# Recurrent attention and gated FFN on eight cores: another order of loads at the start and around the output stage

## The edit

SyncE loads two small constants and then x; the other constants come behind, and GpSimd holds its weight loads back until x3 (then x5) has landed. ScalarE issues the loads of x chunks 6 to 15 itself, behind the LayerNorm operation that frees the buffer. The output stage takes the chunks in the order 8 to 15, 0 to 7, the order in which y is finished; y for its first eight chunks, g for its first four and six chunks of the next batch's x are loaded in the last round of the main stage, and GpSimd no longer waits there for its stores. Residual buffers are eight instead of four, with semaphores apart for g and x. Wq and Wk parts 0 to 3 of batch 1 are loaded in the output stage's second half and 4 to 7 behind it. The memory layout is rearranged to fit.

```diff
@@ -224,27 +224,31 @@
 
         assert self.at <= 40 * 1024
         self.at = 0
-        self.xf = [carve(D, F32) for _ in range(4)]
+        self.xf = [carve(D, F32) for _ in range(8)]
+        self.tf = [carve(D, F32) for _ in range(2)]
+        self.wc_sb = carve(8 * D, BF16)
+        self.at = 40 * 1024
+        self.wv_sb = carve(8 * D, BF16)
         self.yf = [carve(8 * 512, BF16) for _ in range(2)]
         self.gf = [carve(D, BF16) for _ in range(4)]
-        assert self.at == 40 * 1024
-        self.wc_sb = carve(8 * D, BF16)
+        assert self.at <= 84736
+        self.at = 84736
+        self.wqk_sb = [carve(2 * D, BF16) for _ in range(8)]
+        x_at = self.at
         self.xin = [carve(D, F32) for _ in range(6)]
-        self.xt = [carve(D, BF16) for _ in range(2)]
-        self.bn = carve(4 * 12, F32)
-        self.mv = [carve(8, F32) for _ in range(2)]
-        self.rstd = [carve(4, F32) for _ in range(2)]
-        self.nmr = [carve(4, F32) for _ in range(2)]
-        self.at = 85 * 1024
-        self.wqk_sb = [carve(2 * D, BF16) for _ in range(8)]
-        self.wv_sb = carve(8 * D, BF16)
         self.xn = carve(8 * L, BF16)
         self.q_st = [carve(L // 2, BF16) for _ in range(2)]
         self.qt_st = [carve(L // 2, BF16) for _ in range(2)]
         self.k_st = [carve(L // 2, BF16) for _ in range(2)]
         self.kt_st = [carve(L // 2, BF16) for _ in range(2)]
         self.v_st = [carve(D, BF16) for _ in range(3)]
-        self.tf = [carve(D, F32) for _ in range(2)]
+        self.bn = carve(4 * 12, F32)
+        self.mv = [carve(8, F32) for _ in range(2)]
+        self.rstd = [carve(4, F32) for _ in range(2)]
+        self.nmr = [carve(4, F32) for _ in range(2)]
+        self.xt = [carve(D, BF16) for _ in range(1)]
+        self.at = 80 * 1024
+        self.xt.append(carve(D, BF16))
 
         self.at = 0
         self.qd = [carve(L, BF16) for _ in range(2)]
...
@@ -326,7 +332,10 @@
         s = self.sem
         g.memset(self.zero_sb, 0.0).then_inc(s["su_p"], 1)
         g.memset(self.Call, 0.0).then_inc(s["su_p"], 1)
+        g.wait_ge(s["x3"], 16)
         for p in range(8):
+            if p == 1:
+                g.wait_ge(s["x5"], 16)
             g.dma_start(out=self.wqk_sb[p], in_=self.wqkT[p]).then_inc(s["wp%d" % p], 16)
         g.dma_start(out=self.wv_sb, in_=self.wvT).then_inc(s["wv"], 16)
         for b in range(NB):
...
@@ -347,7 +356,8 @@
         for lc in range(NCH):
             it = b * NCH + lc
             g.wait_ge(s["sx"], it + 1)
-            g.tensor_tensor(out=self.xf[lc % 4], in0=self.tf[lc % 2], in1=self.xf[lc % 4],
+            g.wait_ge(s["fx%d" % (lc % 8)], 16 * (2 * b + lc // 8 + 1))
+            g.tensor_tensor(out=self.xf[lc % 8], in0=self.tf[lc % 2], in1=self.xf[lc % 8],
                             op=ALU.add).then_inc(s["xo"], 1)
 
     def pool_gu(self, g, u):
...
@@ -405,10 +415,6 @@
                         g.dma_start(out=self.yD[b, hh // 2, 64 * (hh % 2):64 * (hh % 2) + 64, t0:t0 + 512],
                                     in_=self.y_st[jp][64 * half:64 * half + 64, :]).then_inc(s["yo%d" % jp], 16)
                 self.pool_ffn(g, b, i, hs)
-        for jp in range(2):
-            g.wait_ge(s["yo%d" % jp], 32 * (b + 1) * H)
-        for j in range(2):
-            g.wait_ge(s["go%d" % j], 16 * 16 * (b + 1))
 
     def ewt_at(self, n, q):
 
...
@@ -459,27 +465,23 @@
 
     def sp_program(self, sy):
         s = self.sem
-        for dst, src in ((self.id_sb, self.c_id), (self.half_sb, self.c_half), (self.hm_sb, self.c_hm), (self.hu_sb, self.c_hu),
-                         (self.wm0_sb, self.c_wm0), (self.wm_sb, self.c_wm), (self.tw_col, self.tm_col),
-                         (self.tmr_sb, self.tm_row), (self.idc_sb, self.idec_c), (self.idr_sb, self.idec_r),
-                         (self.mdr_sb, self.mdec_r), (self.pw_sb, self.c_pw), (self.bd_sb, self.c_bd)):
+        for dst, src in ((self.id_sb, self.c_id), (self.tmr_sb, self.tm_row)):
             sy.dma_start(out=dst, in_=src).then_inc(s["const"], 16)
         for lc in range(6):
             self.sp_x(sy, 0, lc)
         for b in range(NB):
             if b == 0:
-                for lc in range(6, 14):
-                    self.sp_x(sy, 0, lc)
+                self.sp_late(sy)
                 self.sp_xn(sy, 0, 0)
             else:
                 self.sp_out(sy, b - 1)
                 sy.dma_start(out=self.wv_sb, in_=self.scr_v).then_inc(s["wvr"], 16)
+                for p in range(4, 8):
+                    self.sp_wqk(sy, p)
             for p in range(16):
                 half, w = p // 8, 16 * b + p
                 j = p % 2
                 cols = slice(1024 * half, 1024 * half + 1024)
-                if p < 2:
-                    self.sp_x(sy, b, 14 + p)
                 sy.wait_ge(s["qe"], w + 1)
                 sy.dma_start(out=self.qD[b, p % 8][:, cols], in_=self.q_st[j]).then_inc(s["sq%d" % j], 16)
                 sy.dma_start(out=self.qtD[b, p % 8][:, cols], in_=self.qt_st[j]).then_inc(s["sq%d" % j], 16)
...
@@ -520,14 +522,22 @@
             self.sp_main(sy, b)
             self.barrier(sy, 2 * b + 1)
         self.sp_out(sy, NB - 1)
-        for k in range(4):
-            sy.wait_ge(s["fo%d" % k], 16 * 4 * NB)
+        for k in range(8):
+            sy.wait_ge(s["fo%d" % k], 32 * NB)
+
+    def sp_late(self, sy):
+        s = self.sem
+        for dst, src in ((self.half_sb, self.c_half), (self.hm_sb, self.c_hm), (self.hu_sb, self.c_hu),
+                         (self.wm0_sb, self.c_wm0), (self.wm_sb, self.c_wm), (self.tw_col, self.tm_col),
+                         (self.idc_sb, self.idec_c), (self.idr_sb, self.idec_r),
+                         (self.mdr_sb, self.mdec_r), (self.pw_sb, self.c_pw), (self.bd_sb, self.c_bd)):
+            sy.dma_start(out=dst, in_=src).then_inc(s["cl"], 16)
+
+    def sp_wqk(self, sy, p):
+        sy.dma_start(out=self.wqk_sb[p], in_=self.scr_qk[p]).then_inc(self.sem["wr%d" % p], 16)
 
     def sp_x(self, sy, b, lc):
         s = self.sem
-        it = b * NCH + lc
-        if lc >= 6:
-            sy.wait_ge(s["lnx"], it - 5)
         sy.dma_start(out=self.xin[lc % 6],
                      in_=self.x[b, lc * 128:lc * 128 + 128, :]).then_inc(s["x%d" % (lc % 6)], 16)
 
...
@@ -535,58 +545,64 @@
 
         return b * len(range(lc % 6, NCH, 6)) + lc // 6 + 1
 
-    def sp_xf(self, sy, b, lc):
-        s = self.sem
-        if lc >= 4:
-            sy.wait_ge(s["fo%d" % (lc % 4)], 16 * (4 * b + lc // 4))
-        sy.dma_start(out=self.xf[lc % 4], in_=self.x[b, lc * 128:lc * 128 + 128, :]).then_inc(s["fx%d" % (lc % 4)], 16)
-
-    def sp_gf(self, sy, b, lc):
-        s = self.sem
-        if lc >= 4:
-            sy.wait_ge(s["sx"], b * NCH + lc - 3)
-        sy.dma_start(out=self.gf[lc % 4], in_=self.gD[b, lc * 128:lc * 128 + 128, :]).then_inc(s["fx%d" % (lc % 4)], 16)
-
-    def sp_yf(self, sy, b, q):
-        s = self.sem
-        if q >= 2:
-            sy.wait_ge(s["s"], b * NCH + 4 * (q - 1))
-        sy.dma_start(out=self.yf[q % 2].rearrange("p (c m) -> p c m", c=8),
+    def sp_xf(self, sy, b, u):
+
+        s = self.sem
+        lc = self.out_chunk(u)
+        if u >= 8:
+            sy.wait_ge(s["fo%d" % (u % 8)], 16 * (2 * b + u // 8))
+        sy.dma_start(out=self.xf[u % 8], in_=self.x[b, lc * 128:lc * 128 + 128, :]).then_inc(s["fx%d" % (u % 8)], 16)
+
+    def sp_gf(self, sy, b, u):
+        s = self.sem
+        lc = self.out_chunk(u)
+        if u >= 4:
+            sy.wait_ge(s["sx"], b * NCH + u - 3)
+        if u == 4:
+            for j in range(2):
+                sy.wait_ge(s["go%d" % j], 16 * 16 * (b + 1))
+        sy.dma_start(out=self.gf[u % 4], in_=self.gD[b, lc * 128:lc * 128 + 128, :]).then_inc(s["fg%d" % (u % 4)], 16)
+
+    def out_chunk(self, u):
+
+        return (u + 8) % 16
+
+    def sp_yf(self, sy, b, k):
+        s = self.sem
+        q = (k + 2) % 4
+        if k >= 2:
+            sy.wait_ge(s["s"], b * NCH + 4 * (k - 1))
+        if k == 2:
+            sy.wait_ge(s["yo0"], 32 * (b + 1) * H)
+        sy.dma_start(out=self.yf[k % 2].rearrange("p (c m) -> p c m", c=8),
                      in_=self.yD[b].rearrange("c p m -> p c m")[:, :, 512 * q:512 * q + 512]
-                     ).then_inc(s["fy%d" % (q % 2)], 16)
-
-    def sp_ostore(self, sy, b, lc):
-        s = self.sem
-        sy.wait_ge(s["xo"], b * NCH + lc + 1)
-        sy.dma_start(out=self.out[b, lc * 128:lc * 128 + 128, :], in_=self.xf[lc % 4]).then_inc(s["fo%d" % (lc % 4)], 16)
+                     ).then_inc(s["fy%d" % (k % 2)], 16)
+
+    def sp_ostore(self, sy, b, u):
+        s = self.sem
+        lc = self.out_chunk(u)
+        sy.wait_ge(s["xo"], b * NCH + u + 1)
+        sy.dma_start(out=self.out[b, lc * 128:lc * 128 + 128, :], in_=self.xf[u % 8]).then_inc(s["fo%d" % (u % 8)], 16)
 
     def sp_out(self, sy, b):
         s = self.sem
         nxt = b + 1 if b + 1 < NB else None
-        self.sp_yf(sy, b, 0)
```

(89 more changed lines are left out.)

## The program it belongs to

```python
xn = _layernorm(x)                                  # x: (16, 2048, 1024) float32
# attention: q, k, v = xn @ Wq.T, xn @ Wk.T, xn @ Wv.T, 16 heads of 64
scores = einsum('bhnm', q, k) / 8, causal
out_t = softmax(scores within the same or the previous segment of 64) @ v
att   = softmax(scores)
pcs   = (att.reshape(b, H, r, seg, L) * exp(index_decays)).sum(-2)
w     = exclusive scan over r: carry * mega + pcs;  w = w / (w.sum(-1) + 1e-5)
kv    = einsum('bhrs,bshd,bshe->brhde', w, k, v)
y     = tw * out_t + (1 - tw) * einsum('brlhd,brhde->bhrle', q, kv)
s     = y @ Wc.T
# FFN on the same xn
g = silu(down(silu(xn @ gate.T) * (xn @ up.T)))     # hidden size 3072, int weights / 127
return x + s * g
```

## The kernel as it stood

| | before |
|---|---|
| median of 3 runs | 2711.93 us (2708.98 to 2712.12) |
| the profiled execution | 2714.77 us, span of the slowest core 2713.2 us |
| spans of the eight cores | 2692.0 to 2713.2 us |
| TensorE busy | 2348.6 us (87%) |
| VectorE / ScalarE / GpSimd busy | 60% / 49% / 15% |
| DMA | 407.05 MB, mean 150 GB/s |
| granted TensorE clock, slowest core | 0.956 |

### Profiler output for the unedited kernel

How to read it: one execution, slowest core, us unless ns; L and a number is a source line. 1 busy time by engine, 2 the same in 40 slices (tenths; PEclk the granted TensorE clock), 3 DMA queues, 4 the chain that set the end, 5 groups by cost and what they waited for, 6 DMA issues and landing times.

```text
span 2713.2 us, 53678 instructions; the slowest of 8 cores (2692.0 to 2713.2 us)
## 1 busy us (share of the span) xinstructions
PE 2348.6 (87%) x17760; PEld 1006.7 (37%) x17760; DVE 1635.1 (60%) x2919; ACT 1337.8 (49%) x3235; POOL 409.3 (15%) x407
## 2 busy tenths in 40 slices
PE   0898699799999999997659978999999999999867
PEld 0443233333344333333224433344333333443323
DVE  1533588478767767883334217766786787677612
ACT  1324566466656655662103236655665666566400
POOL 1000111211111111111230001112111111111105
PEclk9999799899999999998879988999999999999978
DMA  8666997644335434325596454344434433453238
GB/s 168 198 209 154 215 221 170 166 136 121 108 116 161 128 119 147 115 66 148 190 313 206 152 155 125 117 128 150 133 106 131 135 116 106 128 156 108 73 112 294
DMA packets 167980, 407.05 MB, mean 150 GB/s; under 512 B 50976, under 2 KB 73760, under 8 KB 166048
## 3 DMA queue, kind: packets, MB, share of 16 engines
q1 hardware_dynamic: 149232, 357.45, 43.2%
q0 software_dynamic: 18480, 46.15, 9.2%
HBM read 323.85 MB, written 109.05 MB: 160 GB/s over the span
## 4 chain that ended last, share of the span: by engine, by line
PE 52%; DVE 18%; issue 11%; DMA 11%; ACT 6%; POOLq 1%; POOL 1%; DVEq 1%; SPq 0%; ACTq 0%
PE ps_xy L1607 12%; PE ps_xy L1628 12%; DVE nm L1132 6%; PE ps_s L1353 5%; DVE pool L1227 5%; DMA pool<-x 3%; PE ps_xy L1353 3%; PE ps_s L1368 3%; DMA pool<-scr_wd 2%; ACT pool L842 2%; PE ps_pm L1493 2%; PE ps_s L1463 2%; DMA out<-pool 2%; PE ps_s L1450 2%; PE ps_pm L1543 2%
## 5 line engine op out<-in xcount | busy, mean ns | idle before, releaser
L1607 PE MATMUL ps_xy<-pool 128*128 128x512 bf16 x3072 | 795.3, 383 | 34.4 <-DVE pool L1242 21.8
L853 ACT ACTIVATE pool<-ps_s,nm 128x1024 bf16<-128x1024 f32 (+4 forms) x480 | 478.6, 997 | 417.9 <-DVE nm L1132 414.5
L1132 DVE TENSOR_REDUCE nm<-ps_s 128x1 f32<-128x1024 f32 (+4 forms) x480 | 510.7, 1064 | 166.4 <-PE ps_s L1468 148.1
L1628 PE MATMUL ps_xy<-pool 128*128 128x512 bf16 x1536 | 381.4, 388 | 57.4 <-DMA pool<-scr_wd 29.1
L1227 DVE TENSOR_TENSOR pool<-pool 128x1024 bf16<-128x1024 bf16 (+8 forms) x768 | 364.7, 518 | 28.4 <-PE ps_pm L1546 23.9
L1607 PEld LDWEIGHTS ps_xy<-pool 128*128 128x128 bf16 x3072 | 247.4, 98 | 351.8 <-issue 149.4
L424 POOL TENSOR_TENSOR pool<-pool,rt 128x768 bf16<-128x768 bf16 x128 | 191.1, 1507 | 1010.5 <-DVE rt L1183 1010.2
L842 ACT ACTIVATE pool<-ps_s,nm 128x192 bf16<-128x192 f32 x512 | 208.7, 419 | 196.8 <-DVE nm L1122 193.9
L1242 DVE SCALAR_TENSOR_TENSOR pool<-pool,ps_xy 128x512 f32<-128x512 f32 x192 | 132.1, 688 | 167.9 <-ACT pool L911 159.9
L1463 PE MATMUL ps_s<-pool 64*128 64x512 bf16 (+3 forms) x928 | 190.5, 374 | 40.7 <-ACT pool L842 33.6
L1628 PEld LDWEIGHTS ps_xy<-pool 128*128 128x128 bf16 x1536 | 135.5, 99 | 236.4 <-issue 108.0
(11 more groups left out here) (126 smaller groups left out, 2801.1 us busy)
## 6 DMA issues: line engine op xcount, KB each, us to landing
pool<-scr_gu SPq DMA_DIRECT2D x168, 512.0 KB, 3.8
pool<-scr_wd SPq DMA_DIRECT2D x56, 768.0 KB, 8.8
pool<-x SPq DMA_DIRECT2D x64, 512.0 KB, 7.7
pool<-qD SPq DMA_DIRECT2D x64, 256.0 KB, 6.0
pool<-kD SPq DMA_DIRECT2D x64, 256.0 KB, 6.9
pool<-qtD SPq DMA_DIRECT2D x64, 256.0 KB, 8.2
out<-pool SPq DMA_DIRECT2D x32, 512.0 KB, 6.8
pool<-wguT POOLq DMA_DIRECT2D x24, 512.0 KB, 9.2
```

Of the source, the lines that this page charges most:

```text
L853: a.activation(out=self.E[:, e0:e0 + w], in_=self.ring[sl][:, 0:w], func=AF.Exp, bias=self.nm[hp][:, j:j + 1], accum_out=self.acc[hp][:, j ...
L1132: ch.did(v.tensor_reduce(out=self.nm[n % 2][:, j:j + 1], in_=self.ring[sl][:, 0:w], axis=AXX, op=ALU.max, negate=True), s["mx"], NPC * n + ...
L1607: mm = t.matmul(ps, self.wgu[U % NWG][:, 1024 * part + 128 * dc:1024 * part + 128 * dc + 128], self.xb[:, 512 * dc:512 * dc + 512], start= ...
L1628: mm = t.matmul(ps, self.h[:, 512 * hc + 128 * tc:512 * hc + 128 * tc + 128], self.wd[:, 512 * hc:512 * hc + 512], start=hc == 0, stop=hc ...
```

## Measured

Faster: a run takes 1.6% less time than it did.

The changed kernel takes 2668.4 us (median of 4 runs) against 2711.07 us before: ratio 0.9838, 95% interval 0.9819 to 0.9857, so about 43 us faster. One run of the four (2763.18 us, four cores at a lower granted clock) was in the chip's slower state and is left out of the ratio; the other three took 2664.00 to 2669.64 us. The profiled execution has a span of 2665.6 us on its slowest core, core 5, with a granted TensorE clock of 0.956.

What follows compares the result with a forecast made beforehand. Loads and waits, not TensorE, were taken to bound the start and both output stretches. Savings of 37 + 35 + 19 = 91 us off 2711.9, a little taken back for last-round loads, gave 2628 us, range 2598 to 2662.

Steps and rivals of the forecast that it cites:

- The start: Start of the kernel: x issued first, weights held back; first projection matmul at about 53 us instead of 89.87, 37 us less.
- strongest way to lose: Both last rounds and start: new loads delay down-projection weights and barrier, x6 and x7 starve; some 2720 us, slower 0.03.
- The gaps before the output stages: Between last y store and first output matmul: waits removed, about 15 us less in batch 0, 14 in batch 1.
- The output stages: Batch 0: some 25 MB at 310 GB/s, 82 us, 20 less; batch 1: eight residual buffers, perhaps 5 us less.
- The loads in the last round: Last round of the main stage: loads put beside its own weight loads cost a little of the 91 us gain.

## Afterwards

### Why the prediction missed: the places were right, two terms were too large

The forecast was 2628 us (2598 to 2662), the kernel takes 2668.4: faster, as forecast, but by 43 us instead of 84. Two terms of its sum failed. At the start it took the load of x for the only wait, and behind it x chunk 11 waited 28.68 us beside the weights; at the two barriers ahead of the output stages it took nearly the whole gap away, and GpSimd's drain of 8.6 us was left. The stretches in which the change acts were named rightly, and three quarters of the gain lie in the two output stages and the gaps before them: 7.4 + 16.7 + 6.9 + 7.3 = 38.3 us of the 52.4 that the median core gained. The start gave 14.2. (On the slowest core, which sets the measured time, the profiled spans differ by 47.6 us.)

**The start, forecast 37 us less, gave 14.** The step up to the first projection matmul was right: 37 us forecast, 35.0 measured. Its marks were not. The forecast read the first projection matmul at 89.87 us, but that is a later piece of the chain, and the timeline of the kernel before has it 9.9 us earlier:

```profile
79.94 8.61 PE L1353 MATMUL ps_s<-pool 128*128 128x512 bf16 x32 [1.05 <-DVE pool L1047]
```

The same error stood in both of its marks and fell out of the difference: it expected 53 us and the matmul came at 44.8 instead of 79.8. What failed was the silent assumption that the projection would then run through. Wqk is the weights of q and k in eight parts, Wv those of v; parts 1 to 7 and Wv are released together once the load of x chunk 5 has landed, and were issued by 20.6 us. ScalarE issues x chunk 9 and those behind it only from 37 us on, when buffers come free. They then share the DMA engines with all that; chunk 11 took 28.68 us to land where the median x load had taken 7.7 us before. TensorE takes its work in program order, the transposes of chunk 8, whose LayerNorm waits for the statistics of chunk 11, stand behind the first pair of heads, and it sat idle from 54 to 73 us. Of the 35.0 us won up to the first projection matmul, 20.8 were given back before the v projection. The prediction had named starving x as part of its strongest way to lose, but only for chunks 6 and 7, and left it out of the sum.

How much of the 20.8 is order and how much is bytes, four runs tell. With the weights from part 3 on held until chunk 11 had landed, x was in time, but a k store issued behind it took 32.26 us and the v projection started only 2.6 us earlier than the 193.5 us of the changed kernel: the burst of weights starved the smaller transfer beside it at either place. With the same hold and the last stores moved to ScalarE, v started 2.3 us earlier and the hold added nothing to the time. With the weights loaded in step with the projection v started 9.1 us earlier and the kernel was some 14 us faster (ratio 0.9788 to the kernel before instead of 0.9838); with only Wv held back it started 9.6 us earlier on the four cores that kept their clock. So order is worth some 9 us, and that is shown. What the remaining 12 us or so are stays open. With the loads in step TensorE waited for k stores, the engines were still 0.93 busy between 40 and 100 us, at 186 GB/s on the slowest core, and the core that got 229 GB/s started v at 172.5 us, 21 us earlier than the median core of the changed kernel; that speaks for the DMA rate. With only Wv held back the engines were 0.64 to 0.68 busy on the four cores, and TensorE still waited 5 to 8 us for chunk 11 behind the Wqk parts; that speaks for order. No run did away with both waits. The Trainium skill, page "DMA: Bandwidth & Descriptors", section "Queues, rings and completion order", says that each DMA engine takes turns between the queues that have work, a packet at a time. The trace does not contradict this: between 20 and 70 us the two queues moved about as many packets, 1199 for GpSimd and 1006 for ScalarE. It shows no equal halves of time: GpSimd's queue had 71.5% of the engines' time and ScalarE's 22.8%. From these numbers, over 16 engines and 50 us, I estimate 0.48 us of an engine's time for a packet of the weights and 0.18 us for one of x, so a turn each still leaves x the smaller part.

**The gaps before the output stages, forecast 15 and 14 us less, gave 7.4 and 6.9.** The forecast read 17.5 us between the y store and the first output matmul as three waits, for the store, the barrier and the y load, and took 15 of them away. Between the store and the matmul the chain before has, behind the store's 1.96 us:

```profile
1304.07 8.05 POOLq L289
1312.19 7.02 DMA pool<-yD
```

Only the y load (7.02 us) went, and with it the wait for the store. The 8.05 us in the name of GpSimd's queue were not GpSimd waiting for its stores to land: line 289 is the drain in the barrier itself, and it takes 8.59 us in the changed kernel, which no longer has those waits. There the last y stores landed 3.2 to 4.1 us after their issue at 1291.1 and 1291.6 us, and the DMA engines were 0.03 busy in the last 6.2 us of the drain. With the last four stores issued by ScalarE the gaps fell from 11.2 and 11.1 us to 3.4 and 3.3 and the kernel to a ratio of 0.9768, about 19 us below the changed one. ScalarE's drain behind the same kind of stores took 0.17 us. This is shown: the drain of GpSimd was the end of the gap, and it was there to be read in the chain before. What the drain does in its 8 us is not.

**The output stages, forecast 20 and 5 us less, gave 16.7 and 7.3.** Here the sum held. The forecast took some 25 MB at 310 GB/s as the bound of the first, 82 us; it took 87.9. The bytes were right (25.9 MB on the slowest core), the rate was 290 GB/s: the DMA engines were full (share 1.00 at 325 GB/s) only from 1340 us, and 0.75 busy in the 40 us before. In that first part TensorE waited in program order for the LayerNorm of batch 1's first chunks: after three output chunks it stood still from 1313.5 to 1317.7 us. Later it waited 9.6 us for a y load and 9.5 us for the last LayerNorm chunk, and the chain runs through three issues on SyncE's queue of 6.68, 3.23 and 13.24 us, where the longest issue of an output store took 1.37 us in this stage before; none of these was tried by itself. The eight residual buffers were not tried alone, so how the 7.3 us of the last stage divide between them and the loads hoisted into the last round stays open.

**The loads in the last round cost nothing.** The prediction took some 7 us back for them and feared more. The main stages took 1085.4 instead of 1088.6 us and 1065.8 instead of 1066.7, and the wait for the down-projection weights in the last round of batch 0 was 18.27 us in the chain before and 18.54 after.

The two failed terms, 23 us at the start and 15 in the gaps, are nearly all of what separates 84 from 43. With the last stores on ScalarE alone the kernel would have been at 2711 x 0.9768 = 2648 us, inside the range.

### What to carry to other kernels

When a wait at the start is removed, follow the first engine in program order to its next need and ask what that transfer will then be queued beside; loads that are not read until much later should be held back to the pace of their use, since what they starve may be a store as well as a load. When a chain shows a queue's own time at a barrier, ask what would end it if every wait ahead of it were gone: an engine that has only just issued DMAs may be the wrong one to be waited for there. When a stage's DMA engines are full, price it by bytes over the rate seen there, and count only the part in which they will be full.

### What the runs showed of the hardware

- GpSimd's drain took 8.0 to 9.3 us on all cores right behind DMAs that GpSimd had issued, though their data landed in 1.9 to 2.0 us before the change and in 2.7 to 5.1 us after it, and 0.05 us at the first barrier, which in the changed kernel comes 115 us behind the last of them. ScalarE's drain behind three DMA issues took 0.17 us.
- While float32 weights are cast on their way in, the DMA engines are full (share 1.03 between 20 and 60 us) at 208 GB/s by the profile's count; full with plain loads and stores they moved 325 to 331 GB/s. The profile counts 512 KB for a Wqk part of 1 MB in float32. Counted by the float32 bytes, the 5.90 MB of the weights' queue between 20 and 70 us are 11.8 and all that was moved there is 16.5 MB, an estimate of 330 GB/s: the whole difference may lie in the count, and a cast load may cost what its source bytes cost.
- SyncE's issue of a single store took 13.24 us at 1364.69 us, while the DMA engines were full; the median issue on this line took 0.34 us.
- In the run with Wv held back four of eight cores had a mean granted clock of 0.81 through the projection, and 4.20 us instead of 3.45 for 16 matmuls, with TensorE busy for 79.48 of 80 us. They were two cores of each die. A core at 0.81 and the four at 1.00 had done much the same before, idle for 8.25 us on core 7 and 4.84 to 8.32 us on the others; nothing in these runs says why their clocks then differed.
